# Order of the first splits on ScalarE in a two-layer transformer kernel, and one weight load in three transfers

**Trace summary.** How to read it: one execution, slowest core, us unless ns; L and a number is a source line. 1 busy time by engine, 2 the same in 40 slices (tenths; PEclk the granted TensorE clock), 3 DMA queues, 4 the chain that set the end, 5 groups by cost and what they waited for, 6 DMA issues and landing times.

```text
span 135.2 us, 2646 instructions; the slowest of 8 cores (133.4 to 135.2 us)
## 1 busy us (share of the span) xinstructions
PE 126.3 (93%) x891; PEld 108.7 (80%) x891; DVE 92.0 (68%) x298; ACT 89.1 (66%) x242; POOL 80.7 (60%) x89
## 2 busy tenths in 40 slices
PE   5889599989999999999999999989999999899992
PEld 2259298989999999999999979649977976438990
DVE  2543557786878969789787676674659568695641
ACT  3250955899898898888966586665575433798540
POOL 0073795669898778496689239649950796007300
DMA  4899999960799999940200000000000000000001
GB/s 97 197 245 285 363 324 332 332 244 2 242 286 304 324 305 313 365 199 5 78 2 2 5 0 0 0 0 0 5 0 0 0 0 0 0 0 7 0 0 39
DMA packets 4477, 16.57 MB, mean 123 GB/s; under 512 B 624, under 2 KB 1392, under 8 KB 3824
## 3 DMA queue, kind: packets, MB, share of 16 engines
q1 hardware_dynamic: 4464, 16.41, 38.6%
HBM read 16.28 MB, written 0.13 MB: 121 GB/s over the span
## 4 chain that ended last, share of the span: by engine, by line
PE 77%; DMA 7%; DVE 4%; ACT 3%; POOL 3%; SPq 2%; issue 2%; POOLq 0%; DVEq 0%
PE bank_pj L387 24%; PE bank_o L387 12%; DMA qkv_raw<-in_qkv 7%; PE bank_s L387 5%; PE bank_z L387 4%; PE bank_t L466 4%; PE bank_s L455 3%; PE bank_m L387 3%; PE bank_pj L594 3%; PE bank_pj L723 3%; PE bank_z L482 2%; PE bank_pj L523 2%; POOL wqkv_lo L1305 2%; PE bank_z L723 2%; PE bank_m L723 1%
## 5 line engine op out<-in xcount | busy, mean ns | idle before, releaser
L1305 POOL TENSOR_TENSOR wqkv_lo<-qkv_raw,wqkv_hi 128x512 fp32r<-128x512 f32 x24 | 30.4, 1288 | 16.9 <-ACT wqkv_hi L751 9.7
L1325 POOL TENSOR_SCALAR probn<-prob,rinv 128x128 f32<-128x128 f32 (+1 forms) x30 | 12.4, 426 | 10.7 <-DVE rinv L1072 10.6
L387 PE MATMUL bank_pj<-xt_hi,wqkv_hi 128*128 128x256 f32 x64 | 18.7, 300 | 0.0
L751 ACT ACTIVATE wqkv_hi<-qkv_raw 128x512 fp32r<-128x512 f32 x24 | 14.4, 625 | 6.2 <-DMA qkv_raw<-in_qkv 6.2
L805 ACT ACTIVATE prob<-prob,nbias 128x128 f32<-128x128 f32 (+1 forms) x32 | 14.3, 449 | 5.3 <-DVE nbias L1064 5.3
L387 PE MATMUL bank_pj<-xt_hi,wqkv_lo 128*128 128x256 f32 x64 | 17.6, 283 | 0.0
L387 PE MATMUL bank_pj<-xt_lo,wqkv_hi 128*128 128x256 f32 x64 | 17.6, 282 | 0.0
L1064 DVE CUSTOM_DVE_ANT_0 prob<-bank_s,mask_f 128x128 f32<-128x128 f32 (+1 forms) x32 | 10.0, 356 | 4.8 <-PE bank_s L387 4.3
L387 PEld LDWEIGHTS bank_pj<-xt_hi,wqkv_hi 128*128 128x128 f32 x64 | 12.1, 191 | 0.1
L387 PEld LDWEIGHTS bank_pj<-xt_lo,wqkv_hi 128*128 128x128 f32 x64 | 12.0, 191 | 0.0
L387 PEld LDWEIGHTS bank_pj<-xt_hi,wqkv_lo 128*128 128x128 f32 x64 | 12.0, 190 | 0.0
(11 more groups left out here) (284 smaller groups left out, 416.3 us busy)
## 6 DMA issues: line engine op xcount, KB each, us to landing
qkv_raw<-in_qkv SPq DMA_DIRECT2D x7, 768.0 KB, 13.5
q_raw<-in_q SPq DMA_DIRECT2D x2, 1152.0 KB, 10.7
wo_raw<-in_wo SPq DMA_DIRECT2D x8, 256.0 KB, 7.6
ug<-in_ug SPq DMA_DIRECT2D x1, 2048.0 KB, 12.1
l1w<-in_l1w SPq DMA_DIRECT2D x1, 1280.0 KB, 12.1
wd_a<-in_wd SPq DMA_DIRECT2D x1, 1024.0 KB, 14.0
qkv_raw<-in_qkv SPq DMA_DIRECT2D x3, 256.0 KB, 4.6
rows<-in_rows SPq DMA_DIRECT2D x1, 512.0 KB, 13.1
```

The source lines that it names most:

```text
L387: mm = nc.tensor.matmul(dst, lhs, rhs, start=start and n == 0, stop=stop and n == len(pairs) - 1)
L751: return nc.scalar.activation(dst, src, ACT.Copy, **kw)
L1305: return nc.gpsimd.tensor_tensor(dst, src, f32(hi), ALU.subtract)
L1325: a = nc.gpsimd.tensor_scalar(probn[:, u % 2, cs], prob[:, u % 2, cs], rinv[:, u, qt:qt + 1], 1.0, ALU.mult, ALU.mult)
```

**Starting point.**

| what | value |
|---|---|
| time, median of 3 | 136.62 us (136.32 to 150.59) |
| the profiled execution | 137.03 us, span of its slowest core 135.2 us |
| busy over the span | TensorE 93%, VectorE 68%, ScalarE 66%, GpSimd 60% |
| TensorE busy, 14 to 18 us and 30 to 40 us | 2.45 us, 10.00 us |
| granted clock of TensorE, every stretch up to 85 us | 1.00 |
| GpSimd's low half of one 128x512 weight tile | 1.29 us, mean |
| ScalarE's high half of one 128x512 weight tile | 0.63 us, mean |

**Reference program.**

```python
def _layernorm(x): ...            # mean 0, variance 1 over 256
x = L0_attn_x                                     # (4, 256, 256) f32
# 16 heads of 128: k, q, v = W_K x, W_Q x, W_V x; causal softmax(k.q / sqrt(128)); out = W_O z
x = x + _L0_attn_ref(_layernorm(x), W_K, W_Q, W_V, W_O)
# fp8-rounded weights, 768 wide: down(silu(gate) * up)
x = x + _L0_ffn_ref(_layernorm(x), ...)
# one head of 256 with a "cam" bias from a first softmax over 128 of the columns
x = x + _L1_attn_ref(_layernorm(x), ...)
# Hadamard transforms around silu(gate) * up, 1024 wide
return x + _L1_ffn_ref(_layernorm(x), ...)
```

**Change tried.** On ScalarE, the token halves come after the first weight split alone, and the first pair's query and key halves come ahead of the second pair's first weight split. The second pair's weights, one 768 KB transfer before, are loaded as three of 256 KB with a semaphore each, all ahead of the first output weights. Warming products behind the first token transposes fall from 8 to 3, those ahead of the first scores from 5 to 3. The semaphore counts of later loads into the second pair's buffer are adjusted.

```diff
-WARM_LN1, WARM_SCORES, WARM_LN2, WARM_LN3, WARM_LN4 = 8, 5, 1, 1, 2
+WARM_LN1, WARM_SCORES, WARM_LN2, WARM_LN3, WARM_LN4 = 3, 3, 1, 1, 2
...
+        loaded_second = [sem(f"loaded_second{n}") for n in range(3)]
...
-            return loaded_qkv[p % QKV_SLOTS], 16 * (p // QKV_SLOTS + (p % QKV_SLOTS != 0))
+            return loaded_qkv[p % QKV_SLOTS], 16 * (p // QKV_SLOTS + (p % QKV_SLOTS == 2))
...
-            for p in (1, 2):
-                sp.dma_start(qkv_raw[:, p, :, :], qkv_in[p]).then_inc(loaded_qkv[p], 16)
-                sp.dma_start(wo_raw[:, p - 1, :], wo_in[p - 1]).then_inc(loaded_wo[p - 1], 16)
+            for n in range(3):
+                sp.dma_start(qkv_raw[:, 1, n, :], qkv_in[1, :, n * W_PART:(n + 1) * W_PART])\
+                    .then_inc(loaded_second[n], 16)
+            sp.dma_start(wo_raw[:, 0, :], wo_in[0]).then_inc(loaded_wo[0], 16)
+            sp.dma_start(qkv_raw[:, 2, :, :], qkv_in[2]).then_inc(loaded_qkv[2], 16)
+            sp.dma_start(wo_raw[:, 1, :], wo_in[1]).then_inc(loaded_wo[1], 16)
...
             def w_hi(p, which):
...
-                if p == 0:
-                    act.wait_ge(loaded_first[which], 16)
+                if p < 2:
+                    act.wait_ge((loaded_first, loaded_second)[p][which], 16)
...
-            for which in range(3):
-                w_hi(0, which)
+            w_hi(0, 0)
             ln_hi(0)
+            w_hi(0, 1)
+            w_hi(0, 2)
+            proj_part(0, 0)
+            proj_part(0, 1)
             w_hi(1, 0)
-            for which in range(3):
-                proj_part(0, which)
-                if which < 2:
-                    w_hi(1, which + 1)
+            proj_part(0, 2)
+            w_hi(1, 1)
+            w_hi(1, 2)
```

**Predicted.** A chain through three engines was taken to bound the first 30 us, TensorE the rest. The first turn's 1.6 us gain, kept to the end, gave 136.6 - 1.6 = 135.0 us, between 133.8 and 136.3 us.

**After the run.** Faster: a run takes 0.64% less time than it did.

The changed kernel takes 135.75 us (median of 6 runs, 135.52 to 135.87); the kernel before, in the same comparison, has a median of 136.47 us. The ratio is 0.9936 with a 95% interval of 0.991 to 0.9961: faster by 0.6%, some 0.7 us, and by the interval 0.5 to 1.2 us. One of the six runs before, of 150.59 us, was disturbed, and ratios leave such runs out; without it the median before is 136.36 us and the difference 0.6 us. Repeated in a later job the ratio was 0.9913 (0.9891 to 0.9935). The experiments ran in other jobs, where the kernel before had other medians, so they are compared by ratio. The profiled execution after took 135.78 us.

The account below looks back on a forecast made before the run.

Parts of the forecast that it names:

- ScalarE waits for the second pair's weights while the first pair's projections lie ready: ScalarE, program order: sits 4.17 us until weights land at 13.7 us; the new order brings the first projection about 0.9 us earlier.
- the 2.5 us that were forecast: Start of the scores on TensorE: after three warming products, at 14.2 instead of 16.73 us, 2.5 us earlier.
- GpSimd's subtractions end too late and take part of it back: GpSimd before the first turn: subtractions end about 18.5 us, first turn 19.4 instead of 21.03 us; 1.6 us gained.
- Seven warming products fewer could cost the clock: TensorE, first 15 us: clock drops, some 3 us of products at half speed; with later weights, 138.0 us; slower by over 2% 0.05.
- The sum, 136.6 - 1.6 = 135.0 us: Whole kernel: the 1.6 us gained at the first turn stays to the end, the old chain following shifted, giving 135.0 us.

**Why the prediction was right in its direction and wrong in its size.**

The main cause of the measured gain: the kernel before ended, on its slowest core, 118.9 us after the second pair's weights had landed and ScalarE began their split (132.60 us, from 13.71 us); the change takes that path out of the lead. What leads now on the slowest core is the landing of the second half of the token input, and the change leaves that path as long as it was: 123.9 us from the start of the normalised tokens to the last piece of the chain before, 124.0 us after. So the gain is only the distance from the slowest core's end on the path of the weights to the latest end of any core on the path of the tokens: 132.60 to 131.34 us in the two executions profiled. With the token half issued 0.9 us later the kernel took 139.74 us, and the cores that kept the full clock again ended 124.0 us behind their tokens. Loading the second pair's weights in three transfers alone gave a ratio of 0.9932, the new order and fewer warming products with one transfer gave 0.9917, and both together 0.9936 and 0.9913 in two jobs.

- **ScalarE waits for the second pair's weights while the first pair's projections lie ready.** Right. The wait of 4.17 us is gone, and the scores start 2.0 us earlier on the profiled core, whose tokens were 0.5 us later than on the core profiled before. The same 0.5 us is what is missing from the 2.5 us that were forecast.
- **GpSimd's subtractions end too late and take part of it back, with about 0.9 us of new wait on TensorE ahead of the first turn.** Right: 1.01 us measured; the first turn came at 19.93 us, forecast was 19.4 us, and the tokens were 0.5 us later. With the 1.29 us subtraction of the output weights moved behind the first normalisations, that wait was gone and the kernel took 135.08 us. A page of the Trainium skill, "GPSIMD Engine Reference", section "Elementwise — side-by-side cycle accounting", gives two-input operations about 2.6 cycles an element; at 1.2 GHz that would be an estimate of 1.11 us for 512 elements, and the trace has 1.29 us, which decides.
- **Seven warming products fewer could cost the clock.** They did not: the mean granted clock was 0.999 to 1.000 on the eight cores. Putting them back made the way from the tokens to the end 0.4 to 0.5 us longer.
- **The sum, 136.6 - 1.6 = 135.0 us.** This step failed: it took the gain of one core, in one execution, whole from the median, and 0.72 us came of 1.6. That 135.75 us lies between 133.8 and 136.3 us is owed to the width of that range. On one and the same core the size was nearly right: with tokens at 6.82 us, as on the slowest core before, the changed kernel would end at an estimated 6.82 + 124.02 = 130.84 us, 1.76 us ahead of 132.60. But the slowest core is now another one. Its tokens came at 7.33 us, it ends at 131.34 us, and 0.50 us is gone. Another 0.53 us is not in the medians: the execution profiled before took 137.03 us, 0.56 above the median of 136.47, and the one after 135.78, 0.03 above its median. That later weights made the first of them longer is likely, but only this one execution of the kernel before has a trace. 1.76 - 0.50 - 0.53 is 0.73 us, the difference of the medians but for rounding.
- **What could have been read beforehand.** Core 4 of the kernel before had its tokens at 7.35 us and ended at 131.24 us, on a chain that started from the token input, only 1.4 us ahead of the slowest core. The prediction followed the chain of the slowest core alone and carried its gain to the end, without asking where the next core's chain stood.

How much each half of the change is worth by itself stays open below the width of the ratios: the two halves differ by 0.15% with intervals of about 0.3% to either side, and the whole change did not run in the same job as its halves.

**What to carry to other kernels.**

When the metric is the slowest core and a wait on a transfer leads, the landing can differ by core and by execution, as here: write down, for every core, when each early input arrived and how far behind it the core ended, before pricing a change. As long as the change leaves the second-longest path over all cores as it is, that path bounds the gain, and not the wait that is removed: here it stood 1.36 us behind the longest, and the two executions profiled differ by 1.26 us. And two changes that lift the same path need not add: here either one alone gave what both gave, within intervals of about 0.3%.

**What the runs showed of the hardware.**

The same 128 KB half of the token input, issued at 1.15 us, was in use at 3.54 us on one core and 5.12 us on another in one execution of the changed kernel, and, issued 0.9 us later, behind an identity and a weight transfer, at 6.15 to 7.75 us. The Trainium skill's page "DMA: Bandwidth & Descriptors", section "Latency and other measured facts", gives the latency of an access to HBM, the memory that the inputs are read from, as 0.2 us on average and 2 us at high load. The spread of 1.6 us over the cores lies within that; that load is the reason, no run here shows.

In the run with the half issued later, TensorE's clock was granted in full on some cores and not on others. On core 1 TensorE sat idle for 3.94 us behind its first warming products; the granted clock was 0.64 from 8 to 11 us and 0.50 from 11 to 14 us, the lower of its two levels, 1.2 GHz, and that core ended 1.6 us later behind its tokens than those at full clock. The idle time alone does not tell: core 7 sat idle for 3.58 us and kept 1.00, while on core 0 after 2.75 us the four transposes took 1.09 us instead of 0.67, with a granted clock of 0.50 from 9.2 to 10.3 us.
